# Causal attention: value products in halves of 256 columns, maxima one item further ahead

**Trace summary.** The page is one execution under the profiler, slowest core; times in us unless marked ns, Lnnn a source line. Parts: engine busy times, 40 slices in busy tenths (PEclk is TensorE's granted clock), DMA queues, the critical chain, the costliest instruction groups (busy, mean ns, idle before and its releaser), DMA issues. The chain is left out here.

```text
span 1019.6 us, 15520 instructions
## 1 busy us (share of the span) xinstructions
PE 759.5 (74%) x5563; PEld 504.7 (50%) x5563; DVE 712.1 (70%) x1214; ACT 354.5 (35%) x602; POOL 396.7 (39%) x586
## 2 busy tenths in 40 slices
PE   0566897777779998667868945487888787776794
PEld 0345456677669986345544623233333333263462
DVE  9999777999958887999431346688887887064232
ACT  1121581110015611122212525066766676421152
POOL 3344204888869620254160531223233223105053
PEclk9988798999979999878689979589999999989897
DMA  8000000000000000400012127474000000001213
GB/s 195 9 1 1 1 1 1 1 1 1 1 0 2 2 1 11 129 1 0 1 43 66 40 72 238 95 119 70 8 7 9 8 8 8 9 1 35 72 38 108
DMA packets 43024, 35.98 MB, mean 35 GB/s; under 512 B 6182, under 2 KB 37478, under 8 KB 42950
## 3 DMA queue, kind: packets, MB, share of 16 engines
q1 hardware_dynamic: 40390, 29.68, 12.0%
q0 software_dynamic: 2560, 5.31, 1.6%
HBM read 17.51 MB, written 15.89 MB: 33 GB/s over the span
## 5 line engine op out<-in xcount | busy, mean ns | idle before, releaser
L2015 DVE TENSOR_REDUCE blockmax<-c_bank 128x8 f32<-128x1024 f32 x144 | 174.9, 1223 | 47.5 <-PE c_bank L2145 41.3
L2081 ACT ACTIVATE PT<-c_bank 128x1024 f32<-128x1024 f32 x144 | 145.5, 1025 | 72.5 <-PE c_bank L2167 72.4
L2181 PE MATMUL c_bank<-PT,V 128*9 128x256 f32 (+3 forms) x960 | 79.0, 433 | 14.4 <-POOL PT L1966 10.4
L915 PE MATMUL sums<-prod,ident 128*128 128x128 f32 x512 | 68.2, 290 | 26.6 <-DVE prod L947 26.6
L2138 PE MATMUL c_bank<-KA,QA 48*128 48x128 bf16 (+3 forms) x608 | 60.2, 283 | 35.9 <-DMA KA<-qk_parts_dram 16.6
L1966 POOL TENSOR_SCALAR_AFFINE_SELECT PT<-PT 128x256 f32<-128x256 f32 x128 | 49.0, 406 | 82.0 <-ACT PT L2081 81.9
L915 PEld LDWEIGHTS sums<-prod,ident 128*128 128x128 f32 x512 | 62.7, 200 | 31.8 <-DVE prod L947 31.8
L1676 POOL DMA_INDIRECT routed_results<-results_m,rows_m x48 | 46.0, 958 | 79.8 <-DVE results_m L1650 76.7
L2167 PE MATMUL c_bank<-QA,KA 51*128 51x128 bf16 (+3 forms) x480 | 57.1, 303 | 17.6 <-DMA QA<-nrows 17.0
L1656 DVE TENSOR_TENSOR r_h_m<-r_silu_m,r_gu_m 128x256 f32<-128x256 f32 x48 | 20.2, 421 | 68.3 <-ACT r_silu_m L1641 68.3
L391 PE MATMUL gu_f<-gu_wT,xqT_f 128*128 128x352 f32 x128 | 51.7, 558 | 17.3 <-DVE h_f L311 17.3
(11 more groups left out here) (342 smaller groups left out, 1842.1 us busy)
## 6 DMA issues: line engine op xcount, KB each, us to landing
sorted_rows<-blank SPq DMA_DIRECT2D x2, 1584.0 KB, 11.9
rows_m<-sorted_rows SPq DMA_DIRECT2D x12, 264.0 KB, 4.4
qk_parts_dram<-qk_parts SPq DMA_DIRECT2D x8, 384.0 KB, 3.3
QA<-qk_parts_dram SPq DMA_DIRECT2D x6, 384.0 KB, 7.0
KA<-qk_parts_dram SPq DMA_DIRECT2D x6, 384.0 KB, 8.6
back_m<-routed_results SPq DMA_DIRECT2D x8, 256.0 KB, 3.7
qk_parts_dram<-qk_parts SPq DMA_DIRECT2D x8, 256.0 KB, 3.3
m_gu<-in_rt_gate SPq DMA_DIRECT2D x1, 1024.0 KB, 5.9
```

The costliest lines, as they stand in the source:

```text
L915: ins = nc.tensor.matmul(sums[:, kind, 0], k.ident[:, :], prod[:, kind, e // HALF, :, e % HALF, :], start=(e == 0), stop=(e == DH - 1))
L2015: nc.vector.tensor_reduce(blockmax[:, h % 2, :, HALFQ * n:HALFQ * (n + 1)], slot_of((1, m)).rearrange("p b (n c) -> p b n c", c=P), AX.X, ...
L2081: nc.scalar.activation(PT[:, u % PRING, :, :], slot_of((0, u)), ACT.Exp, scale=SCALE).then_inc(s_pt, 1)
L2181: ins = nc.tensor.matmul(O[32 * g:32 * g + DH + 1, f * P:f * P + n], V[:, b, j, h, :], PT[:, u % PRING, b, o:o + n], start=(j == 0), stop= ...
```

**Starting point.**

- median of 3 runs: 1016.0 us (1013.13 to 1016.06)
- profiled execution: 1021.32 us, span 1019.6 us
- TensorE, stretch 701.39 to 715.32 (13.93 us): 11.21 us busy, granted clock 1.00
- VectorE, ScalarE, GpSimd, same stretch: 11.32, 9.53, 4.22 us busy
- maxima's reductions, L2015 x144: 1223 ns each
- exponentials, L2081 x144: 1025 ns each
- first maximum item to the last score items: about 644 to 880 us

**Computes.**

```python
def _L1_attn_ref(x, Wqkv, bqkv, Wproj, bproj):
    ...
    att = jnp.einsum('bhqd,bhkd->bhqk', q, k) * scale
    att = jnp.where(causal[None, None], att, jnp.float32(-jnp.inf))
    att = jax.nn.softmax(att, axis=-1)
    y = jnp.einsum('bhqk,bhkd->bhqd', att, v)
    y = y.transpose(0, 2, 1, 3).reshape(b, t, c)
    return y @ Wproj + bproj
```

**Change tried.** A value group was all columns of a pair of items, issued behind every second score item. Now it is 256 of the 512 columns of the pair, so that a head has nine groups (the ninth item alone is one whole group), and `values_due` puts one behind each score item. Pieces that cross column 256 are cut in two. `AHEAD` is one more, and TensorE turns a head's row maxima as soon as three further maximum items are done. `outs_due`, which is not in the diff, is `values_due(u - 1) // len(VALUES)`.

```diff
--- before.py
+++ after.py
@@ -1702,7 +1702,7 @@
 
 ITEMS = [[(0, 0)], [(0, 1)], [(1, 0), (6, 0)], [(1, 1)], [(2, 0), (7, 0)], [(2, 1), (5, 1)], [(3, 0), (4, 0)], [(3, 1), (6, 1)],
          [(5, 0), (4, 1)]]
-VALUES = [(0, 1), (2, 3), (4, 5), (6, 7), (8,)]
+VALUES = [((0, 1), 0), ((0, 1), 1), ((2, 3), 0), ((2, 3), 1), ((4, 5), 0), ((4, 5), 1), ((6, 7), 0), ((6, 7), 1), ((8,), None)]
 
 
 def runs_of(i):
@@ -1712,7 +1712,7 @@
 
 BLOCKS = [x for p in range(HALFQ) for x in runs_of(p) + runs_of(QT - 1 - p)]
 NST, NMX = len(ITEMS), len(BLOCKS) // HALFQ
-AHEAD = NMX + 5
+AHEAD = NMX + 6
 SETTLE = 3
 BEHIND = 2
 MASKS = [[k for k, (j, par) in enumerate(item) if PLACE[j] % 2 == par] for item in ITEMS]
@@ -1733,6 +1733,17 @@
     return u // NST, out
 
 
+def half_of(u, half):
+
+    out = []
+    for j, par, f, o, n in pieces_of(u)[1]:
+        low, high = (0, BANK) if half is None else (half * BANK // 2, (half + 1) * BANK // 2)
+        low, high = max(o, low), min(o + n, high)
+        if low < high:
+            out.append((j, par, f + (low - o) // P, low, high - low))
+    return out
+
+
 def masks_through(u):
 
     return u // NST * NMASK + sum(map(bool, MASKS[:u % NST + 1]))
@@ -1740,7 +1751,7 @@
 
 def group_with(u):
 
-    return u // NST * len(VALUES) + next(g for g, items in enumerate(VALUES) if u % NST in items)
+    return u // NST * len(VALUES) + max(g for g, (items, _) in enumerate(VALUES) if u % NST in items)
 
 
 def maxima_due(u):
@@ -1760,8 +1771,7 @@
 
     if u >= HEADS * NST - 1:
         return HEADS * len(VALUES)
-    done = max(0, u + 1 - BEHIND)
-    return done // NST * len(VALUES) + sum(items[-1] < done % NST for items in VALUES)
+    return max(0, u - BEHIND)
 
 
 def outs_due(u):
@@ -2168,18 +2178,18 @@
                     ins.then_inc(s_st, 1)
 
                 def value_group(a):
-                    h, items = a // len(VALUES), VALUES[a % len(VALUES)]
+                    h, (items, half) = a // len(VALUES), VALUES[a % len(VALUES)]
                     last = h * NST + items[-1]
                     pe.wait_ge(s_pt, last + 1)
                     pe.wait_ge(s_mk, masks_through(last))
-                    if items[0] == 0:
+                    if a % len(VALUES) == 0:
                         wait(pe, s_ot, h)
-                    todo = [(k, u, x) for u in (h * NST + i for i in items) for k, x in enumerate(pieces_of(u)[1])]
+                    todo = [(k, u, x) for u in (h * NST + i for i in items) for k, x in enumerate(half_of(u, half))]
                     for k, u, (j, par, f, o, n) in sorted(todo, key=lambda x: x[0]):
                         for b in range(BATCH):
                             g = 2 * par + b
                             ins = nc.tensor.matmul(O[32 * g:32 * g + DH + 1, f * P:f * P + n], V[:, b, j, h, :], PT[:, u % PRING, b, o:o + n],
-                                                   start=(j == 0), stop=(a % len(VALUES) == len(VALUES) - 1), skip_group_check=True)
+                                                   start=(a % len(VALUES) == 0), stop=(a % len(VALUES) == len(VALUES) - 1), skip_group_check=True)
                     ins.then_inc(s_av, 1)
 
                 maxima = rows = values = 0
@@ -2189,6 +2199,9 @@
                     while maxima < maxima_due(u):
                         max_item(maxima)
                         maxima += 1
+                        if rows < (maxima - SETTLE) // NMX:
+                            max_to_rows(rows)
+                            rows += 1
                     while rows < rows_due(u):
                         max_to_rows(rows)
                         rows += 1
```

**Forecast.** No engine is full; SyncE's issue queue sets 14.28 us a head against 13.93, 5 us over 15 heads. With 1 us more at the end, about as much less at the start and 1 us for late rows: 6 us, 1022 us (1012 to 1030).

**Effect.** The edit cost 0.97% of the run time.

The changed kernel takes 1027.09 us (median of 16 runs, 1021.65 to 1030.92), the kernel before 1015.85 us (16 runs beside it). The ratio is 1.0097, 95% interval 1.0072 to 1.0123: slower by about 10 us by that ratio, and by 11.2 us between the medians.

The account below looks back on a forecast made before the run.

Parts of the forecast that it names:

- The sum of the loop: Head loop through SyncE's issue queue: 3.68 + 2.03 + 5.80 + 2.77 = 14.28 us a head, 0.35 us more than 13.93.
- most of the wait for the rows: TensorE before each head's first score item: sending row maxima one item earlier would by itself take most of 14.8 us.
- Start and end: Outside the head loop: 1 us more at the end, from four half groups left over, about as much less at the start.
- A further 1 us: Row maxima landing behind output transfers: 1 us more in all.
- The step that was short: Whole kernel: 5 us over 15 heads, 6 us in all; no term for TensorE's clock.
- The strongest other way: SyncE's queue: output transfers do not hold up the rows, most of 14.8 us goes, 1006 us; faster had chance 0.15.

**Why the prediction was right, and where it was short.**

**Cause.** The change is slower because ScalarE copies a finished head's output behind the fourth item's exponentials instead of ahead of them. The copy now ends 1.94 us after the fourth score item starts; in the kernel before it ended 1.10 us after it. Eight output transfers, 5.8 us of issuing on SyncE, follow the copy, and the next head's row maxima stand behind them. Before the change SyncE had 0.58 us to spare between the last transfer and the rows; now it has 0.04. A head takes 14.24 us instead of 13.93, and behind TensorE's longer waits its granted clock falls in some heads, which costs about as much again. Three runs show it. Moving the copy alone one item later in the kernel before, with whole value groups and old maxima, gave 1027.33 us, ratio 1.0076 (1.0042 to 1.0109). Putting the copy back ahead of the exponentials in the changed kernel, with halves and earlier maxima kept, gave 13.47 us a head and 1018.69 us, ratio 1.000 (0.997 to 1.003). Putting the rows ahead of the output transfers in the changed kernel gave 997.39 us, ratio 0.9785, at 12.73 us a head.

**The sum of the loop.** A loop through SyncE's queue of 14.28 us a head was forecast, 5 us in all. The trace has 14.24 us, and 15 x 0.31 = 4.7 us. The terms held: the copy came 1.94 us behind the fourth score item against 2.03, the transfers took 5.80 us as forecast, and the first score item starts 2.75 us after the rows are issued against 2.77. That earlier maxima would bring the loop nothing behind that queue was right: with the old maxima and the halves the kernel took 1028.22 us, ratio 1.0106. That by themselves they would take most of the wait for the rows is not borne out: with the copy back ahead of the exponentials TensorE still stood 1.45 us for them in a head of 13.47 us.

**Start and end.** About 1 us less at the start and 1 us more at the end were forecast; 1.20 less and 1.22 more were measured. The start is the earlier maxima: with the old maxima it took 17.82 us again, against 17.83 in the kernel before and 16.63 in the changed one. The number at the end was met by luck. The reason given was that more value groups are left over there, but the last value products took 1.47 us in both traces; what differs is at least that the clock granted to TensorE fell twice in that stretch after the change and once before. A further 1 us, for rows that land later behind output transfers, did not come: 2.75 us from issue to use against 2.77.

**The step that was short.** The forecast was 6 us in all, the measured loss about 10. It priced the longer wait for the rows at its own length and put a change of TensorE's clock at nothing. TensorE stands idle 1.45 us for the rows instead of 0.84, and behind that wait the granted clock fell in three heads of the trace: they took 15.6 to 15.7 us, 1.4 us more each, at a mean granted clock of 0.89, with matmuls at the lower level (1.2 instead of 2.4 GHz; a value group of eight records 1.04 us instead of 0.62). With three matmuls in that wait whose result nobody uses, and nothing else changed, the kernel took 1020.92 us, ratio 1.0039 (1.0011 to 1.0066), against 1.0097 (1.0072 to 1.0123): about 6 us are the clock, and the 4 us that remain agree with the sum of the loop. Over these runs the mean granted clock of the whole kernel was 0.907, against 0.898 in the changed kernel. The Trainium skill, "TensorE: Matmul & The Clock Gate", section "What's actually happening", says that the slow clock is the default and activity lifts it. The trace of the run with these matmuls agrees: from 676 to 872 us the granted clock stays at 1.00, and no head of its loop took longer than 14.7 us.

**The strongest other way.** It was that the output transfers would not hold up the rows, with 1006 us. In the changed kernel's trace the row maxima lay ready in nrows at 705.24 us and were issued at 707.57, straight behind the last output transfer; they were held up by 2.3 us. The trace agrees for SyncE: it issued the first output transfer of a head at 701.75 us, 0.02 us after the copy that the transfer waits for had ended.

**A rival that fell.** The halves need more and shorter matmuls: 189 to 190 records a head instead of 161, 11.62 us of TensorE's time instead of 11.20. It does not set the pace: with all of them in place and the rows sent ahead of the output transfers, 12.73 us a head were reached.

**What stays open.** Of the heads without a fall one took 0.35 us longer, where SyncE paused between two issues, and one 0.8 us, where TensorE stood 1.91 us with no cause that the profile shows. These come to about 1.1 us of the stage; their cause was not looked into. Why the clock falls in one head and not in the next, with the same wait, is open as well, and so is what made the end 1.22 us longer.

**What to carry to other kernels.**

When a schedule moves an item, follow what the same count moves on the other engines: here one function for TensorE's value groups also placed a copy on ScalarE and eight issues on SyncE, and the loop closed there. A queue that issues in program order belongs on the critical path with its issuing time, 0.72 us an output transfer here; put what the next item waits for ahead of what only has to be done some time. And price a longer idle wait of TensorE not only by its length: look at the granted clock of the heads behind it.

**What was not expected of the hardware.**

- With TensorE idle for 1.45 us in each head of 14.24 us, and a second time for 1.17 us for the copy, the granted clock fell in some heads: 3 of 15 in one trace, and 5 in that with the old maxima, where the waits were 1.57 and about 1.3 us, each fall costing about 1.4 us. Shorter waits could do it too: with the copy moved alone in the kernel before they were about 1.0 us for the rows and 1.0 us for the copy, and the clock fell in 3 heads, at about 0.8 us each. Waits of 0.84 us for the rows, beside others of 0.3 to 0.65 us, in each head of 13.93 us brought no fall in the trace of the kernel before; nor did waits of 1.17 us for the copy alone, in the heads of 12.73 us with the rows sent first.
- The fall can hide a gain: with the copy back ahead of the exponentials a head took 13.47 us in the trace, and the timed runs had a median of 1018.69 us; with the wait for the rows filled with unused matmuls as well it was 1008.11 us.
